# DVE's first turned vectors placed ahead of the second group's statistics, and its wait for modulation rows placed at their first use

## The chip, the cores and the metric

The kernel runs on one core of a Trainium2 chip. The metric is device time in microseconds, the median of the runs; lower is better. TensorE (PE) multiplies and transposes, DVE does row statistics, minima and element-wise work, ACT applies functions with a bias and a scale per partition, POOL and SP issue transfers, and POOL also does some element-wise work.

## What is computed

One transformer block with adaptive layer norm. Two conditioning vectors give six modulation vectors each: shift, scale and gate for attention (SA, CA, GA) and for the feed-forward part (SB, CB, GB).

```python
mod = (_silu(c) @ wmod).reshape(2, 6, 1, -1)
sa, ca, ga, sb, cb, gb = (mod[:, i] for i in range(6))
h = _layernorm(x) * (1 + ca) + sa
x = x + ga * attention(h)            # 16 heads of 32, causal
h = _layernorm(x) * (1 + cb) + sb
x = x + gb * ffn(h)                  # shared expert + 6 of 64 routed experts
```

`ga` and `gb` are first pushed away from zero, to at least 0.25 in size with their sign kept. x has 2 batches of 1024 rows of 512 numbers in float32.

## The kernel before, in words

The 2048 rows are 16 tiles of 128; four tiles make a group (g = 0 to 3, groups 0 and 1 are batch 0). Each engine has one program written out by hand, and semaphores join them; an engine runs its own program strictly in the order written.

**The first stage** makes the modulated, transposed rows hT. PE multiplies the conditioning vectors with wmod (`vector(n)`, L792), ACT copies each result to `mod_row` (`keep_vector`, L1107), DVE adds 1 to a scale or fixes a gate (`correct(n)`, L1335 to L1344). SA, CA and GA are needed with one number per partition, so PE turns them (`turn_vector(n)`, L806) and DVE keeps the turned form in modT (`keep_turned(n)`, L1349). The order of vectors is SA, CA, GA, CB, SB, GB, so `correct(1)` is the 1 + ca, and `turn_vector(1)` waits for it and for `keep_turned(0)`, because both turns use one PSUM bank.

For the rows, DVE takes the statistics of a group (`moments(g)`, L1312 to L1317), ACT the square root (`deviation_of(g)`, L1111), DVE then the reciprocal and the standardized rows in place (`standardize(g)`, L1322 and L1326). PE turns the standardized tiles (`turn_x(g)`, L818) into four banks, and ACT writes them to hT with modT's scale and shift (`modulate(g)`, L1121). PE's order at the start is `vector(0)`, `vector(1)`, `turn_vector(0)`, `turn_vector(1)`, `turn_x(0)`, `turn_x(1)`, then the eight projection pieces of the first attention step (`project`, L847 and L840), then `vector(2)`, `vector(3)`, `turn_x(2)`, `turn_x(3)`, `vector(4)`, `vector(5)`, `turn_vector(2)`. ACT's order is `deviation_of(0)`, `keep_vector(0)`, `keep_vector(1)`, `deviation_of(1)`, `modulate(0)`, `modulate(1)`, then its share of the projections.

**Attention** has eight steps, one for each batch and group of four heads, of which the first six run in a loop. A step has 32 units (a tile of queries of one head): PE makes scores (L862, mask L864), DVE the row minimum (`lows`, L1358), ACT the exponential (`exps`, L1132), PE transposes the result (L874), and DVE and ACT copy it in turn (L322). Between the units PE computes the projections of the next step; POOL splits them into two parts (L330, L332), and SP lays these out with 32 transfers (`lay_parts`, L346) before the next step begins.

**The modulation rows.** The vectors CB, SB and GB are needed with one number per column. SP copies them to all partitions with twelve transfers (`keep_mod_rows`, L604, into rowsB, semaphore rows_out), once the vectors are corrected, and waits for the last of them before it goes on. Their first use is `normalize(0, 0)`, in unit 19 of the last attention step; `beside(n)` puts such work of the next stage between the units of that last step (`boga`, L1497, in unit 8).

**Afterwards** come the output projection, the second layer norm and the routing for four groups, then the shared expert with the routed ones. There POOL adds each expert's rows into the output with transfers that follow one another.

DVE's program for the start is this, with the two places that the diff touches:

```python
moments(0); standardize(0)
moments(1); standardize(1)
correct(1); keep_turned(0); keep_turned(1)
...
dve.wait_ge(const_g, 7)
dve.wait_ge(rows_out, 16 * N_ROWS)
lows(0, 0); lows(0, 1)
```

Of the kernel before, what the change touches and what calls it, by code (L numbers as in the profile page):

```python
# [82 lines left out]
def build(nc, x, wqkv, bqkv, wo, bo, gatew, wgu, wd, shgu, shd, c, wmod, out):  # L83
# [9 lines left out]
    with ExitStack() as ctx:  # L93
# [3 lines left out]
        def sem(name):  # L97
            return ctx.enter_context(nc.semaphore(name))
# [60 lines left out]
        const_g = sem("const_g")  # L159
# [7 lines left out]
        rows_out = sem("rows_out")  # L167
# [19 lines left out]
        N_ROWS = len(ROWS) * B * B  # L187
# [386 lines left out]
        with nc.Block() as block:  # L574
# [713 lines left out]
            def _(dve):  # L1288
# [17 lines left out]
                def moments(g):  # L1306

                    tiles = range(g * GT, (g + 1) * GT)
                    row = slice(g * GT, (g + 1) * GT)
                    dve.wait_ge(x_in[g], 16)  # L1310
                    for t in tiles:
                        nc.vector.bn_stats(stats[:, t, :], xs1[g // HB][:, t % TB, :]).then_inc(ln_v, 1)  # L1312
                    dve.wait_ge(ln_v, g * N1 + GT)
                    for t in tiles:
                        nc.vector.bn_aggr(mv[:, t, :], stats[:, t, :]).then_inc(ln_v, 1)
                    dve.wait_ge(ln_v, g * N1 + 2 * GT)
                    nc.vector.tensor_scalar(var[:, row], mv[:, row, 1], EPS, None, ALU.add).then_inc(ln_var, 1)  # L1317

                def standardize(g):
                    row = slice(g * GT, (g + 1) * GT)  # L1320
                    dve.wait_ge(ln_std, g + 1)
                    nc.vector.reciprocal(rstd[:, row], std[:, row]).then_inc(ln_v, 1)  # L1322
                    dve.wait_ge(ln_v, g * N1 + N1)
                    for t in range(g * GT, (g + 1) * GT):
                        x_t = xs1[g // HB][:, t % TB, :]
                        nc.vector.tensor_scalar(x_t, x_t, mv[:, t, 0:1], rstd[:, t:t + 1],  # L1326
                                                ALU.subtract, ALU.mult).then_inc(xn_ready, 1)

                def correct(n):

                    m = MODS[n]
                    row = mod_row[:, m, :]
                    dve.wait_ge(mod_out, n + 1)
                    if m in (CA, CB):
                        nc.vector.tensor_scalar(row, row, 1.0, None, ALU.add).then_inc(mod_fix, 1)  # L1335
                    elif m in (GA, GB):

                        nc.vector.scalar_tensor_tensor(out=size, in0=row, scalar=-1.0, in1=row,
                                                       op0=ALU.mult, op1=ALU.max).then_inc(mod_fix, 1)
                        dve.wait_ge(mod_fix, FIXES[m] - 3)  # L1340
                        nc.vector.tensor_scalar(size, size, 0.25, None, ALU.max).then_inc(mod_fix, 1)
                        nc.vector.tensor_scalar(twice_pos, row, 0.0, 2.0, ALU.is_ge, ALU.mult).then_inc(mod_fix, 1)
                        dve.wait_ge(mod_fix, FIXES[m] - 1)
                        nc.vector.scalar_tensor_tensor(out=row, in0=twice_pos, scalar=1.0, in1=size,  # L1344
                                                       op0=ALU.subtract, op1=ALU.mult).then_inc(mod_fix, 1)

                def keep_turned(n):
                    dve.wait_ge(modT_mm, n + 1)
                    nc.vector.tensor_copy(modT[:, MODS[n], :, :],  # L1349
                                          psum[:, TURN_BANK[n], :].rearrange("p (k b x) -> p k b x", b=B, x=HALF)[:, :, :, 0])\  # L1350
                        .then_inc(modT_out, 1)


                def lows(it, n):
                    i, h = units[n]
                    dve.wait_ge(s_ready, it * NU + n + 1)

                    nc.vector.tensor_reduce(low[:, i % 2, h:h + 1], s_bank(n)[:, 0:(i + 1) * P], AX_X, ALU.min)\  # L1358
                        .then_inc(low_ready, 1)
# [27 lines left out]
                def add(it, t):  # L1387
                    row = xs[it % 2][:, t, :]
                    dve.wait_ge(x3_in[it % 2], (it // 2 + 1) * 16)
                    dve.wait_ge(yt_mm, it * GT + t + 1)  # L1390
                    nc.vector.tensor_tensor(row, row, psum[:, bank_of["ty", it, t], :], ALU.add).then_inc(x1_done, 1)
                    wait_alone(dve, x1_done, it * GT + t + 1)
                    nc.vector.bn_stats(stats3[:, t, :], row).then_inc(l2_v, 1)
                    if t < GT - 1:
                        return
                    wait_alone(dve, l2_v, it * N2 + GT)
                    for u in range(GT):
                        nc.vector.bn_aggr(mv3[:, u, :], stats3[:, u, :]).then_inc(l2_v, 1)
                    dve.wait_ge(l2_v, it * N2 + 2 * GT)
                    nc.vector.tensor_scalar(var3, mv3[:, :, 1], EPS, None, ALU.add).then_inc(l2_var, 1)  # L1400

                def normalize(it, t):
                    b = it // HB
                    if t == 0:
                        dve.wait_ge(l2_std, it + 1)
                        nc.vector.reciprocal(rstd3, std3).then_inc(l2_v, 1)
                        dve.wait_ge(l2_v, it * N2 + 2 * GT + 1)
                        if it:
                            dve.wait_ge(h2_out[it - 1], 16)
                            dve.wait_ge(h2t_mm, it * KD)  # L1410
                    nc.vector.scalar_tensor_tensor(out=x_mod[:, t % 2, :], in0=xs[it % 2][:, t, :],
                                                   scalar=mv3[:, t, 0:1], in1=rowsB[:, 0, b, :],
                                                   op0=ALU.subtract, op1=ALU.mult).then_inc(l2_v, 1)
                    dve.wait_ge(l2_v, it * N2 + 2 * GT + 2 + t)
                    nc.vector.scalar_tensor_tensor(out=h2[:, t, :], in0=x_mod[:, t % 2, :],
                                                   scalar=rstd3[:, t:t + 1], in1=rowsB[:, 1, b, :],
                                                   op0=ALU.mult, op1=ALU.add).then_inc(h2_ready, 1)
# [75 lines left out]
                def beside(n):  # L1493

                    if n == 8:
                        for b in range(B):
                            i_ = nc.vector.tensor_tensor(boga[:, :, b], boT[:, :], modT[:, GA, :, b], ALU.mult)  # L1497
                        nc.vector.memset(carry[:, :], 0.0)
                        nc.vector.memset(carry_bf[:, :], 0.0).then_inc(bg_ready, 1)
                        dve.wait_ge(bg_ready, 1)  # L1500
                    kind, it, t = BESIDE.get(n - 1, (None, 0, 0))
                    if kind == "ty":
                        add(it, t)
                    if 19 <= n < 23:
                        normalize(0, n - 19)
                    if n == 28:
                        pick(0, [0])
                    elif 30 <= n:
                        pick(0, [n - 29])
# [71 lines left out]

                moments(0)
                standardize(0)
                moments(1)
                standardize(1)
                correct(1)
                keep_turned(0)
                keep_turned(1)
                dve.wait_ge(small_in, 32)
                nc.vector.tensor_scalar(bqs, bq[:, 0, :], -SCALE, None, ALU.mult).then_inc(bqs_ready, 1)  # L1590
                dve.wait_ge(bqs_ready, 1)
# [10 lines left out]
                keep_turned(2)  # L1602
                for n in range(3, 6):
                    correct(n)
                dve.wait_ge(const_g, 7)
                dve.wait_ge(rows_out, 16 * N_ROWS)
                lows(0, 0)
                lows(0, 1)
                pairs(step)(dve)
# [131 lines left out]
```

## Time and profile before

| | |
|---|---|
| median of 3 runs | 1472.62 us (1471.13 to 1474.41) |
| profiled execution, its own time | 1482.92 us |
| its span, from the first to the last instruction | 1481.0 us |
| PE busy | 1368.0 us (92%) |
| PE weight loads busy | 959.2 us (65%) |
| DVE busy | 835.2 us (56%) |
| ACT busy | 602.2 us (41%) |
| POOL busy | 364.7 us (25%) |
| mean granted clock of PE | 0.969 |

Busy shares are means over stages with different limits. Durations below are of the profiled execution, whose time lies above the median of the runs. The granted clock is a share of full speed: 1.00 is 2.4 GHz and 0.50 is 1.2 GHz. The time of the start is read from the chain that ended last, which is followed back from the last instruction, each time to what released it.

### The profile page before, as it was taken

To read this page: it belongs to the slowest core of one execution; us is meant where nothing else is said; L and a number is where in the kernel's file an instruction comes from. 1 tells how busy PE (TensorE), PEld (TensorE's weight loads), DVE (VectorE), ACT (ScalarE), POOL (GpSimd) and SP (SyncE) were. 2 spreads that over 40 slices of the span, in tenths; PEclk is the share of its full clock that TensorE was granted. 3 is DMA by queue.
4 is the path that set the end of the run, shared out by engine and by line. 5 is a ranking of instruction groups with operands and counts; after the bars stand their busy time and mean duration, and the time that the engine had idled before them with its cause. 6 is when DMAs were issued, how large, how long until landed. Compare 5 with 4: busy or idle time off the path is not lost.

```text
span 1481.0 us, 25438 instructions
## 1 busy us (share of the span) xinstructions
PE 1368.0 (92%) x8884; PEld 959.2 (65%) x8884; DVE 835.2 (56%) x1672; ACT 602.2 (41%) x1317; POOL 364.7 (25%) x332
## 2 busy tenths in 40 slices
PE   6979989998999998957899799999999999999997
PEld 3446565655666664544689677777676677677676
DVE  3537555665656564677666136646555555655652
ACT  2336555664656564623322123323333323323321
POOL 0110202010110200006816633232332333223331
PEclk8989999999999999977899999999999999999999
DMA  8543414150524224234341459989989989998953
GB/s 312 120 96 80 101 46 101 51 115 18 114 62 90 73 58 161 86 117 159 129 116 16 134 134 333 341 258 342 332 227 340 327 259 307 332 317 245 343 139 37
DMA packets 83464, 257.88 MB, mean 174 GB/s; under 512 B 14208, under 2 KB 14592, under 8 KB 73984
## 3 DMA queue, kind: packets, MB, share of 16 engines
q1 hardware_dynamic: 61872, 212.77, 44.2%
q0 software_dynamic: 21456, 43.35, 13.8%
q8 instruction: 78, 1.28, 0.4%
q14 instruction: 58, 0.48, 0.1%
HBM read 186.99 MB, written 33.98 MB: 149 GB/s over the span
## 4 chain that ended last, share of the span: by engine, by line
PE 47%; DMA 34%; issue 8%; DVE 6%; POOL 3%; ACT 2%; SPq 1%; POOLq 0%; DVEq 0%; ACTq 0%
DMA out<-arena,slot_tok 29%; PE psum L847 12%; PE psum L874 7%; PE psum L862 6%; PE psum L887 5%; PE psum L931 4%; PE psum L1037 4%; PE psum L1072 3%; POOL slot_dram L740 2%; DMA out<-arena 2%; PE psum L1032 1%; PE psum L864 1%; PE psum L792 1%; PE psum L895 1%; DVE arena2b L1358 1%
## 5 line engine op out<-in xcount | busy, mean ns | idle before, releaser
L1032 PE MATMUL psum<-wbuf,arena 128*128 128x352 f32 x1024 | 324.1, 459 | 0.0
L1358 DVE TENSOR_REDUCE arena2b<-psum 128x1 f32<-128x128 f32 (+7 forms) x256 | 192.3, 754 | 171.4 <-PE psum L864 161.6
L1032 PEld LDWEIGHTS psum<-wbuf,arena 128*128 128x128 f32 x1024 | 189.2, 190 | 87.3 <-DMA wbuf<-wd 0.2
L1132 ACT ACTIVATE arena2b<-psum,arena2b 128x128 f32<-128x128 f32 (+7 forms) x256 | 189.8, 742 | 123.6 <-DVE arena2b L1358 118.2
L1273 ACT ACTIVATE arena<-psum 128x352 f32<-128x352 f32 x96 | 44.5, 464 | 465.4 <-PE psum L1032 309.7
L1631 DVE TENSOR_TENSOR guT_lo<-psum,guT_hi 128x256 fp32r<-128x256 f32 x192 | 59.2, 350 | 268.3 <-ACT guT_hi L1265 267.9
L778 POOL DMA_INDIRECT out<-arena,slot_tok x64 | 106.9, 1670 | 346.9 <-DMA out<-arena,slot_tok 285.2
L847 PE MATMUL psum<-hT,wg 128*128 128x512 f32 x384 | 184.5, 608 | 1.9 <-ACT arena2a L296 1.8
L874 PE MATMUL psum<-ident,arena2b 128*128 128x128 f32 x1152 | 173.7, 276 | 3.5 <-DVE arena2b L322 1.9
L862 PE MATMUL psum<-ks,qs 128*128 128x512 f32 (+3 forms) x384 | 151.4, 453 | 20.3 <-ACT arena2b L1132 12.0
L740 POOL DMA_INDIRECT slot_dram<-entry,dest_u x96 | 100.2, 1043 | 188.6 <-DVEq L103 160.0
L322 ACT COPY arena2b<-psum 128x512 f32<-128x512 f32 (+2 forms) x192 | 101.7, 530 | 88.3 <-PE psum L874 87.5
L874 PEld LDWEIGHTS psum<-ident,arena2b 128*128 128x128 f32 x1152 | 123.8, 142 | 10.2 <-DVE arena2b L322 4.0
L330 POOL CAST arena2a<-arena2a 128x512 fp32r<-128x512 f32 x28 | 17.1, 609 | 411.8 <-ACT arena2a L296 343.6
L1689 DVE TENSOR_TENSOR wd_lo<-wbuf,wd_hi 128x1024 fp32r<-128x1024 f32 (+1 forms) x128 | 116.2, 950 | 0.0
L862 PEld LDWEIGHTS psum<-ks,qs 128*128 128x128 f32 x384 | 64.5, 191 | 66.5 <-issue 48.3
L847 PEld LDWEIGHTS psum<-hT,wg 128*128 128x128 f32 x384 | 68.0, 195 | 56.4 <-issue 52.8
L1282 ACT CAST wd_hi<-wbuf 128x1024 fp32r<-128x1024 f32 (+1 forms) x128 | 100.8, 843 | 0.0
L322 DVE COPY arena2b<-psum 128x128 f32<-128x128 f32 (+3 forms) x192 | 92.6, 482 | 10.8 <-PE psum L874 10.5
L1653 DVE SCALAR_TENSOR_TENSOR arena<-psum,arena,rowsB 128x512 f32<-128x512 f32 x128 | 89.3, 737 | 5.5 <-issue 5.5
L1072 PE MATMUL psum<-wd_hi,guT_hi 128*128 128x512 f32 (+1 forms) x192 | 91.7, 477 | 0.0
L1037 PE MATMUL psum<-sh_hi,xeT_hi 128*128 128x352 f32 x256 | 87.4, 341 | 3.2 <-DVE xeT_lo L1620 3.2
(160 smaller groups left out, 2154.4 us busy)
## 6 DMA issues: line engine op xcount, KB each, us to landing
wbuf<-wgu SPq DMA_DIRECT2D x64, 1408.0 KB, 7.5
wbuf<-wd SPq DMA_DIRECT2D x64, 512.0 KB, 8.5
qs<-arena2a SPq DMA_DIRECT2D x124, 128.0 KB, 2.4
ks<-arena2a SPq DMA_DIRECT2D x124, 128.0 KB, 2.4
wbuf<-wd SPq DMA_DIRECT2D x64, 192.0 KB, 10.8
xs<-x SPq DMA_DIRECT2D x8, 1024.0 KB, 12.1
wm<-wmod SPq DMA_DIRECT2D x6, 1024.0 KB, 13.7
oT_dram<-arena2b SPq DMA_DIRECT2D x8, 512.0 KB, 3.0
```

What stands on the lines that cost most here:

```text
L322: ins = nc.scalar.copy(dst, src) if mine == 0 else nc.vector.tensor_copy(dst, src)
L740: pool.indirect_dma_start(out=slot_dram, out_offset=bass.IndirectOffsetOnAxis(ap=dest_u[it % 2][:, t, k:k + 1], axis=0), in_=entry[it % 2] ...
L778: pool.indirect_dma_start(out=out, out_offset=bass.IndirectOffsetOnAxis(ap=slot_tok[:, t:t + 1], axis=0), in_=dsc[m % AB], in_offset=None, ...
L847: last = nc.tensor.matmul(psum[:, p_bank(r, p), :], wg[:, k * 3 + part, :], hT[:, k, b * S + n * GN:b * S + (n + 1) * GN], start=(k == 0), ...
L862: nc.tensor.matmul(s[:, a:e], qs[b][:, h, i * P:(i + 1) * P], ks[b][:, h, a:e], start=True, stop=(e < w))
L874: last = nc.tensor.transpose(psum[:, BANKS[m % 2], (j - j0) * P:(j - j0 + 1) * P], prob[:, n % 4, j * P:(j + 1) * P], ident[:, :])
L1032: last = nc.tensor.matmul(psum[:, 2 + up, 0:F], xeT[m % 2][:, k, :], gu_of(wbuf[e % WB])[:, k, cols], start=(k == 0), stop=(k == KD - 1))
L1037: last = nc.tensor.matmul(psum[:, 2 + up, 0:F], xeT_parts[x][:, k, :], gu_of(sh_parts[q][w])[:, k, cols], start=(k == 0 and (x, w) == PROD ...
L1072: last = nc.tensor.matmul(psum[:, d_bank(m), :], guT_parts[n % 2][x][0:w, k, :], parts[y][0:w, k, :], start=(q == 0 and k == 0 and (x, y) ...
L1132: nc.scalar.activation(prob[:, n % 4, 0:w], s_bank(n)[:, 0:w], ACT.Exp, bias=low[:, i % 2, h:h + 1], scale=-1.0, accum_out=den[:, i % 2, h ...
L1358: nc.vector.tensor_reduce(low[:, i % 2, h:h + 1], s_bank(n)[:, 0:(i + 1) * P], AX_X, ALU.min)\
L1689: i_ = nc.vector.tensor_tensor(wd_parts[e % 2][1][0:rows, ks, :], wd_of(wbuf[e % WB])[0:rows, ks, :], wd_parts[e % 2][0][0:rows, ks, :].bi ...
```

## The change

DVE does `correct(1)`, `keep_turned(0)` and `keep_turned(1)` between `standardize(0)` and `moments(1)`. The two waits that stood in front of the first row minimum stand in `beside(8)`, in front of `boga`.

```diff
                 def beside(n):
                     if n == 8:
+                        dve.wait_ge(const_g, 7)
+                        dve.wait_ge(rows_out, 16 * N_ROWS)
                         for b in range(B):
@@
                 moments(0)
                 standardize(0)
-                moments(1)
-                standardize(1)
                 correct(1)
                 keep_turned(0)
                 keep_turned(1)
+                moments(1)
+                standardize(1)
                 dve.wait_ge(small_in, 32)
@@
                 for n in range(3, 6):
                     correct(n)
-                dve.wait_ge(const_g, 7)
-                dve.wait_ge(rows_out, 16 * N_ROWS)
                 lows(0, 0)
                 lows(0, 1)
                 pairs(step)(dve)
```

## Rows read from the trace of the kernel before

**Rows 1.** The chain that ended last, 0 to 100 us: start, duration, what.

```profile
30.87 20.62 PE psum L847 x48
...
78.84 2.39 DMA rowsB<-arena1a
```

**Rows 2.** DVE in order of time, 12 to 36 us: start, duration, what, count.

```profile
16.31 1.91 DVE L1326 TENSOR_SCALAR xs<-xs,arena1b 128x512 f32<-128x512 f32 x4
18.14 2.47 DVE L1312 BATCH_NORM_STATS2 arena1b<-xs 128x6 f32<-128x512 f32 x4
...
21.70 1.92 DVE L1326 TENSOR_SCALAR xs<-xs,arena1b 128x512 f32<-128x512 f32 x4
...
23.87 0.16 DVE L1349 COPY modT<-psum 128x8 f32<-128x8 f32 x1
```

**Rows 3.** PE in order of time, 16 to 33 and 60 to 90 us.

```profile
16.59 0.66 PE L806 MATMUL psum<-ident,arena1a 128*128 128x128 f32 x4
24.18 1.08 PE L806 MATMUL psum<-ident,arena1a 128*128 128x128 f32 x4 [6.93 <-DVE modT L1349]
...
71.98 0.23 PE L864 MATMUL psum<-mask_bf,ident_bf 128*128 128x128 bf16 x1
82.14 0.48 PE L862 MATMUL psum<-ks,qs 128*128 128x128 f32 x1 [9.93 <-ACT arena2b L1132]
```

**Rows 4.** DVE in order of time, 60 to 84 us.

```profile
73.21 0.69 DVE L1344 SCALAR_TENSOR_TENSOR arena1a<-arena1a 128x512 f32<-128x512 f32 x1
81.31 0.49 DVE L1358 TENSOR_REDUCE arena2b<-psum 128x1 f32<-128x128 f32 x2 [7.40 <-DMA rowsB<-arena1a]
```

**Rows 5.** Two stretches: length, busy PE, PEld, DVE, ACT, POOL, clock, DMA share, GB/s.

```profile
25.30:28.00 2.70, 2.70 (x14) 2.70 (x13) 0.24 (x2) 1.70 (x3) 0.00 (x0) 0.50 1.02 425
...
893.00:1481.00 588.00, 561.96 (x2496) 418.43 (x2494) 324.44 (x554) 191.06 (x416) 183.91 (x135) 1.00 0.90 279
```

**Rows 6.** ACT in order of time, 12 to 36 and 58 to 84 us.

```profile
15.97 1.26 ACT L1107 COPY arena1a<-psum 128x512 f32<-128x512 f32 x2
21.25 0.20 ACT L1111 ACTIVATE arena1b<-arena1b 128x4 f32<-128x4 f32 x1 [4.02 <-DVE arena1b L1317]
26.22 6.19 ACT L1121 ACTIVATE hT<-psum,modT 128x512 f32<-128x512 f32 x8 [4.76 <-PE psum L818]
...
71.45 1.28 ACT L1132 ACT_TABLE_LOAD   x1
```

**Rows 7.** Short stretches, PE alone: length, busy PE, granted clock, DMA share, GB/s.

```profile
19.00:19.50 0.50, 0.00 (x0) 0.73 1.02 377
...
29.00:29.50 0.50, 0.50 (x4) 0.53 1.19 492
...
73.50:74.00 0.50, 0.00 (x0) 0.85 0.91 205
...
87.00:87.50 0.50, 0.50 (x4) 0.50 0.00 0
87.50:88.00 0.50, 0.50 (x2) 1.00 0.00 0
```

**Rows 8.** SP's queue in order of time, 60 to 160 us.

```profile
71.86 7.58 SPq L604 DMA_DIRECT2D rowsB<-arena1a  x12
...
112.86 11.20 SPq L346 DMA_DIRECT2D ks<-arena2a  x16
```

**Rows 9.** The chain that ended last: projection blocks of two attention steps.

```profile
82.97 3.41 PE psum L847 x4
...
90.41 1.98 PE psum L847 x4
...
151.22 1.72 PE psum L847 x4
...
156.09 1.98 PE psum L847 x4
```

**Rows 10.** DVE in order of time, in the last attention step.

```profile
563.42 0.56 DVE L1358 TENSOR_REDUCE arena2b<-psum 128x1 f32<-128x384 f32 x1 [0.30 <-PE psum L864]
```

## The prediction

> **What bounds the kernel now.** I read the chain of waits first, from the start of the span to the first attention units, then DVE's own order of instructions at the two places the diff touches, then TensorE's and ACT's in the same stretches, and last the granted clock. The chain shows two places where DVE or a transfer holds everything. In the first, the start, it runs through DVE's statistics of both groups and the first turned vector, and only at 30.87 reaches the 48 matmuls of the first projections [rows 1]. In the second, the twelve copies of the modulation rows end the chain at 78.84 plus 2.39 us, and DVE's first row minimum follows [rows 1]. DVE's order says why: the turned vector's copy at 23.87 stands behind the second group's standardization of 21.70 [rows 2], though its input, the transposes of 16.59, was long there [rows 3]; and the first minimum at 81.31 had 7.40 us of idle DVE before it, ended by the row transfers [rows 4]. TensorE sat idle in both gaps: 6.93 us before 24.18 and 9.93 us before 82.14 [rows 3]. Behind that the work is a chain of TensorE steps, and from 893 on the DMA engines are 0.90 busy [rows 5].
>
> **Part one, the turned vectors go first.** Nothing is added or removed: one correction and two copies of DVE are moved ahead of one group's statistics. They issue no DMA, and pass no queue of SP or POOL. ACT had both modulation vectors copied at 15.97 + 1.26 = 17.23 [rows 6], so the correction can follow standardize(0) at 18.14, where moments(1) starts now [rows 2]. The first copy stood 23.87 - 21.70 = 2.17 us behind the start of a standardization; so it starts at 16.31 + 2.17 = 18.48 and ends 0.16 later, at 18.64. TensorE began its turn 0.15 us after that copy (24.03 to 24.18): now at 18.79. The turn takes 0.66 us at the full clock or 1.08 us at the half clock [rows 3].
>
> This is where the change adds a wait. The second copy, keep_turned(1), needs that turn, which ends at 19.45 or 19.87, and moments(1), standardize(1) and the scaled bias are queued behind it on DVE. It starts at 19.5 to 19.9, so moments(1) starts at 19.6 to 20.0 in place of 18.14, 1.5 to 1.9 us late. From the start of moments(1) to the end of standardize(1) it is 21.70 + 1.92 - 18.14 = 5.5 us [rows 2], as now, so they end at 25.1 to 25.5. Two others wait for that: TensorE's turn of the second group, and ACT, which has the deviation of group 1 queued ahead of modulate(0). That deviation comes at 21.25 plus 1.5 to 1.9, about 23, and four modulated pieces at 6.19 / 8 = 0.77 us each end at about 26.1 [rows 6], in time for the projections.
>
> TensorE turns group 0 beside the statistics and has 16 transposes left at 25.5. At the half clock one takes 2.70 / 13 = 0.21 us, by its weight loads [rows 5], so they end at 25.5 + 3.4 = 28.9, and the projections start 1.9 us earlier than the 30.87 of now. I take the half clock because TensorE would have stood idle for some 2 us before. In the rows the clock came back at 29.47 (29.00:29.50 is at 0.53 on the mean), 5.3 us after TensorE took up work at 24.18, and a second time at 87.5, again 5.3 us after 82.14 [rows 3, 7]. From 25.5 that gives 30.8: the projections' first 1.9 us run at the half clock and lose 0.95. **Part one gives 1.9 - 0.95, about 0.9 us.** Bounds: at the full clock throughout, the 16 transposes take half, 1.7 us, the projections start at 25.1 + 1.7 = 26.8 and the gain is 4.0 us; if the half clock lasts until 32.8 the gain is nil. A loss needs it longer still, and that is the rival below. I take 0.9 as the value nearest to the two rises in the rows.
>
> **Part two, the wait moves to its first use.** Two waits leave the front of the first minimum. Of these the one on the row transfers ended the 7.40 us; the one on POOL's constants is not what the row names. What is late next is DVE itself: the last correction runs from 73.21 to 73.90 [rows 4]. TensorE's scores were issued at 71.98 and take 0.23 [rows 3], and ACT's load of the exponential's table ends at 71.45 + 1.28 = 72.73 [rows 6]. So the minimum starts at 73.9. **Part two gives 81.31 - 73.90 = 7.4 us**; the rows leave little room about it.
>
> The copies themselves are not removed: SP issues them in 7.58 us from 71.86 and waits for them itself, as before, so no buffer is reused earlier, and they then lie beside the first units. Laying the next step's parts is the next thing on SP, ended at 112.86 + 11.20 = 124.06 [rows 8], while the next step's first projections are at 151 [rows 9]; that cover of over 25 us hides what they delay. If it were gone, the 7.58 us of issue would be back on the path. In the last step the two moved waits stand ahead of four small instructions, with the minima and copies of that step queued behind. That step's rows stand near 563 us, so their signals are over 480 us old there. Such a wait costs at least nothing; at most I put 0.1 us, and DVE idles 0.30 us for TensorE right behind [rows 10], which hides it; with that idleness gone, 0.1 us would count. I take nothing.
>
> **The clock behind part two.** TensorE's work stopped at 72.21 and its clock fell at 73.85, 1.65 us later; in the first gap it stopped at 17.25 and the clock fell at 19.23, 2.0 us later [rows 3, 7]. So from 82.14 on TensorE ran at the half clock for 5.3 us. What that cost: from the first to the third block of projection matmuls took 90.41 - 82.97 = 7.44 us there, and 156.09 - 151.22 = 4.87 us in the same place of the next step [rows 9]: 2.57 us. With the change TensorE restarts 0.83 us after the minimum as now (81.31 to 82.14), at 74.7, after 2.5 us of idleness. Bounds: nothing, where the clock has fallen by then and comes back as late as now; 2.6 us, where it doesn't fall, or is back at once. The fall would precede the restart by only 0.5 to 0.9 us, and a short fall need not cost as much as a long one: I take half, **1.3 us**.
>
> Here a rule weighs against the rows. The rows show the fall 1.65 and 2.0 us after the last work. The Trainium skill, in "TensorE: Matmul & The Clock Gate", section "Seeing it yourself", reports a run in which the clock fell 5.2 us after the last matmul. By that the clock term would be the whole 2.6 us in place of 1.3.
>
> **The sum:** 0.9 + 7.4 + 1.3 = 9.6 us. It is made against the profiled execution, 1482.92 us with a span of 1481.0, and gives 1473.3 there. That execution lies 10.3 us above the median of the runs, 1472.62, so I carry the difference over: 1463.0 us.
>
> **Rivals.** (a) *The clock holds through the short gaps.* Then part one gives 4.0, part two 7.4 and the clock 2.6: 14.0 us, 1458.6. For it: the gaps become 1.5, some 2 to 4, and 2.5 us, where they were 7 and 10. Against: both falls came within 2.0 us [rows 3, 7]. The Trainium skill's section "Seeing it yourself" in "TensorE: Matmul & The Clock Gate" would favour this one. (b) *The lead is given back later.* From 893 on the DMA engines are 0.90 busy and TensorE no longer sets the pace alone [rows 5]; if the transfers there kept the time of now, the result would be 1472.6. Against: their first data come from the stage before, and nothing in the code goes by absolute time. Seven of the 9.6 us would have to be lost. (c) *TensorE's half clock lasts through the first projections.* Place: the 48 matmuls of 20.62 us [rows 1], which now follow short bursts of transposes with a pause between. Each microsecond at the half clock costs half of itself; the lead in front of and behind them, 1.9 + 8.7 = 10.6 us, is used up when it lasts 21 us. Over the whole block it costs 20.6 us: 10 us slower, 1482.6. Against: both rises came 5.3 us after the restart. (d) *Only one part does what it says:* the rows' wait was the last of several and DVE is held at 73.9 by something hidden. The idle row names the transfers alone, and scores and table are ready by 72.7; without part two 0.9 us would be left, 1471.7.
>
> **Chances and range.** My forecast, a gain of 7 to 11.5 us: 0.74. Rival (a), 0.14. Rival (b) 0.06 and (d) 0.02, both no change that can be told. Rival (c), 0.04. A measurement of this kernel can tell some 0.2%, 2.9 us, from no change. So faster 0.88 (the forecast and a), same 0.08 (b and d), slower 0.04 (c). The unknown terms alone give 1472.6 - 14.0 = 1458.6 to 1472.6 - 7.4 = 1465.2; half the spread of the runs shown, 1471.13 to 1474.41, is 1.6 us, and a part of the lead lost on the way to the end adds at the upper side; both lower extremes together are unlikely: 1458 to 1468.
>
> **What the profile after would show.** Right: DVE's first modT copy near 18.5, the second near 19.7, moments(1) behind it; the first projection matmul near 29; the first minimum directly behind the last correction, with no idle row that names the row transfers; 7 to 8 us less between them; the start of the expert stage earlier by the same amount as the first attention unit. Wrong: standardize(1) later than 25.5, a first projection later than 30.9, a minimum that still waits, the clock at half after 35, or a lead at 100 us that is smaller at 890.

## The result and the profile after

| | before | after |
|---|---|---|
| median of 20 runs each | 1476.71 us (1463.19 to 1489.66) | 1469.26 us (1462.68 to 1481.87) |
| ratio, 95% interval | | 0.9955 (0.9934 to 0.9975) |
| profiled execution, span | 1481.0 us | 1463.8 us |

The changed kernel is faster by 0.25 to 0.66%, 3.7 to 9.7 us. The ratio leaves out the three slowest runs of before, which lie more than 1.5% above its fastest; over all twenty runs of each kernel the medians differ by 7.45 us and the means by 8.7. The forecast was 9.6 us and faster. But the forecast time, 1463.0 with a range of 1458 to 1468, misses the 1469.26: it stood on a median of before, 1472.62 from three runs (the first three of the twenty), that 20 runs put at 1476.71. The 17.2 us between the two profiled spans are no measure of the change either; the experiments show why.

The chain of waits of the changed kernel, over its first 100 us (start, duration, what), answers to [rows 1] and [rows 9]:

```profile
18.56 0.08 DVE modT L1349
18.64 0.14 issue
18.78 1.10 PE psum L806 x4
19.90 0.17 DVE modT L1349
...
25.52 3.60 PE psum L818 x16
29.12 20.62 PE psum L847 x48
...
72.07 0.29 DVE arena2b L1358
...
73.41 3.55 PE psum L847 x4
...
80.43 1.98 PE psum L847 x4
```

The first projections start at 29.12 in place of 30.87, the first row minimum at 72.07 in place of 81.31, and the third block of projections in attention at 80.43 in place of 90.41. The row transfers are gone from the chain. So 10.0 us are won by then: 1.75 at the first projections, 9.24 at the minimum.

DVE in order of time, 12 to 36 us and 56 to 84 us, beside [rows 2] and [rows 4]:

```profile
18.14 0.42 DVE L1335 TENSOR_SCALAR arena1a<-arena1a 128x512 f32<-128x512 f32 x1
18.47 0.16 DVE L1349 COPY modT<-psum 128x8 f32<-128x8 f32 x1
19.90 0.17 DVE L1349 COPY modT<-psum 128x8 f32<-128x8 f32 x1 [1.27 <-PE psum L806]
19.98 2.46 DVE L1312 BATCH_NORM_STATS2 arena1b<-xs 128x6 f32<-128x512 f32 x4
...
71.46 0.69 DVE L1344 SCALAR_TENSOR_TENSOR arena1a<-arena1a 128x512 f32<-128x512 f32 x1
72.07 0.48 DVE L1358 TENSOR_REDUCE arena2b<-psum 128x1 f32<-128x128 f32 x2
```

The first four start within 0.1 us of what the prediction worked out (18.14, 18.48, 19.5 to 19.9, 19.6 to 20.0). The minimum follows the last correction with no idle time; the 7.40 us row is gone. The idle 1.27 us ahead of the second copy is the wait that the change adds.

The granted clock of the changed kernel in short stretches, PE alone (length, busy PE, clock, DMA share, GB/s), beside [rows 7]:

```profile
18.50:19.00 0.50, 0.22 (x1) 0.68 1.04 385
...
22.00:22.20 0.20, 0.20 (x3) 0.78 1.04 410
...
25.40:25.60 0.20, 0.08 (x1) 0.75 0.98 410
...
28.50:29.00 0.50, 0.50 (x5) 0.59 1.06 442
29.00:29.50 0.50, 0.50 (x3) 1.00 1.07 442
...
72.50:73.00 0.50, 0.10 (x1) 1.00 0.93 209
...
73.20:73.40 0.20, 0.20 (x4) 0.72 1.05 246
...
76.50:77.00 0.50, 0.50 (x5) 0.80 0.98 205
```

The clock fell at 18.7, just ahead of the second turn, and came back at 22.1, 3.3 us after TensorE had taken up work at 18.78. It fell a second time at 25.5, as TensorE restarted on the second group after 2.76 us of idleness, and came back at 28.9, as those 16 transposes ended, so that the projections ran at the full clock from the first on (20.62 us). At the second place TensorE took up work at 72.90, after 2.44 us of idleness, and the clock was still full then; it fell only afterwards, at 73.3, stood at half in the first block of projections (3.55 us at 73.41, where 1.72 is usual) and came back at about 76.7.

SP's queue in order of time, 60 to 130 us, beside [rows 8]:

```profile
70.12 7.56 SPq L604 DMA_DIRECT2D rowsB<-arena1a  x12
79.47 0.33 SPq L667 DMA_DIRECT2D slot_dram<-empty  x1
...
102.88 10.95 SPq L346 DMA_DIRECT2D ks<-arena2a  x16
```

The twelve copies take as long as before, now beside the first units, and the next step's parts are laid by 113.83. The first output projection starts at 555.6 in place of 566.6 and the first routed matmul at 860.1 in place of 870.9: at the door of the routed stage the lead is 10.8 us. From there to the end of the span it is 610.1 us in the profile of before and 603.7 in that of after, with the same program.

### The profile page after: what moved, and what is told of

Read it like the earlier page. It is cut to its first block, busy times and chain, and to the rows that moved or that the text cites. A ratio compares the mean times of both kernels' runs of the same rounds, so it can differ in the third digit from the quotient of the medians.

```text
span 1463.8 us, 25438 instructions
## 1 busy us (share of the span) xinstructions
PE 1366.1 (93%) x8884; PEld 959.6 (66%) x8884; DVE 833.9 (57%) x1672; ACT 601.6 (41%) x1317; POOL 369.0 (25%) x332
## 4 chain that ended last, share of the span: by engine, by line
PE 58%; DMA 24%; issue 7%; DVE 6%; POOL 3%; ACT 2%; POOLq 0%; SPq 0%; DVEq 0%; ACTq 0%
DMA out<-arena,slot_tok 20%; PE psum L847 12%; PE psum L1032 7%; PE psum L874 7%; PE psum L1072 6%; PE psum L862 6%; PE psum L887 5%; PE psum L1037 4%; PE psum L931 4%; POOL slot_dram L740 2%; DMA out<-arena 2%; PE psum L864 1%; PE psum L1021 1%; PE psum L792 1%; PE psum L895 1%
## 5 line engine op out<-in xcount | busy, mean ns | idle before, releaser
L322 DVE COPY arena2b<-psum 128x128 f32<-128x128 f32 (+3 forms) x192 | 92.6, 482 | 10.8 <-PE psum L874 10.5
```

The costliest lines, as they stand in the source:

```text
L322: ins = nc.scalar.copy(dst, src) if mine == 0 else nc.vector.tensor_copy(dst, src)
```

## The experiments

Theory: the start gives some 10 us, both parts work each by itself, and all of it reaches the end; the routed stage only scatters the runs. Rival: the routed stage takes back a share, which would make the measured 6.6 us (0.0045 of 1476.7) the true size. All times are medians, with the ratio to runs of before on the same chip where it says something; the ratio is not the quotient of the two medians and can differ from it by 0.001.

**The first part alone.**

```diff
@@ attention's first minima, in the changed kernel
+                dve.wait_ge(const_g, 7)
+                dve.wait_ge(rows_out, 16 * N_ROWS)
                 lows(0, 0)
@@ beside(8)
-                        dve.wait_ge(const_g, 7)
-                        dve.wait_ge(rows_out, 16 * N_ROWS)
```

> The first part alone: DVE keeps the turned vectors ahead of moments(1), and the wait for the modulation rows stays in front of the first row minimum. If the start is worth what the two traces show (first projections at 29.12 in place of 30.87), the first minimum comes near 79.6 with a wait for the row transfers of about 7.4 us still in front of it, and the total falls by 1 to 3 us. If the stall of DVE behind the second turn cost as much as the move wins, the first projections come at 30.5 or later and the total does not fall.

1476.6 us against 1479.41, ratio 0.9982 (0.9955 to 1.0009): the total alone doesn't tell it from no change. The trace does. DVE in order of time, 66 to 82 us:

```profile
70.96 0.69 DVE L1344 SCALAR_TENSOR_TENSOR arena1a<-arena1a 128x512 f32<-128x512 f32 x1
79.04 0.49 DVE L1358 TENSOR_REDUCE arena2b<-psum 128x1 f32<-128x128 f32 x2 [7.39 <-DMA rowsB<-arena1a]
```

The minimum comes 2.27 us earlier than before, and the wait for the rows in front of it is whole, 7.39 us: SP's copies moved forward with everything else. The first projections start at 27.57 here, with 21.67 us for the block because its beginning ran at the half clock. The third block of projections comes at 87.65, 2.76 us earlier than before. The stall of DVE costs less than the move wins.

**The second part alone.**

```diff
@@ DVE's start, in the changed kernel
+                moments(1)
+                standardize(1)
                 correct(1)
                 keep_turned(0)
                 keep_turned(1)
-                moments(1)
-                standardize(1)
```

> The second part alone: DVE's order at the start is as before, the two waits stand at their first use. If the row transfers' wait was all that held the first minimum, the first projections stay near 30.9, the minimum comes at 73.8 to 73.9 and the total falls by 7 to 10 us. If something else held it, the minimum stays later than 75 and the total falls by less than 4 us.

1471.05 us against 1479.41, ratio 0.9942 (0.9918 to 0.9967), 8.4 us. The chain of waits, 20 to 80 us:

```profile
30.19 20.62 PE psum L847 x48
...
73.15 0.29 DVE arena2b L1358
...
74.49 2.57 PE psum L847 x4
```

From the end of the projections to the first minimum it is 73.15 - 50.81 = 22.34 us; before, by [rows 1, 4], 81.31 - 51.49 = 29.82. That is 7.48 us, the 7.4 of the prediction. The moved waits were all that held the minimum, and the idle row names the transfers. The two parts together, 2.8 + 8.4 us, make what the cuts below give for the whole, within the intervals.

**Without the 64 routed experts,** both kernels. The shared expert alone follows the attention; the routed experts' products and the loads of their weights are left out.

```diff
-        order = [("shared", t) for t in range(FIRST)]
-        for e in range(E):
-            order.append(("routed", e))
...
+        order = [("shared", t) for t in range(NT)]
```

> The kernel before without the 64 routed experts: the shared expert alone follows the attention, and no routed weights are loaded. This is the base for the next run. Time some 900 to 950 us, with a spread of the runs under 2 us if the spread of the whole kernel (1463 to 1490) comes from the routed stage, and of 10 us or more if it comes from the stages before.

> The changed kernel without the 64 routed experts. If the lead of the start is carried to the end of every stage before the routed experts, it is 9.5 to 11 us faster than the same cut of the kernel before. If the lead is given back between the first attention unit and the shared expert, it is less than 7 us faster.

971.58 us (969.59 to 973.44, five runs) and 963.19 us (960.52 to 963.94): 8.4 us between the medians, 9.2 between the means. The time lies above the 900 to 950 us expected. The spread of some 4 us lies between the two that had been named, far below the 27 us of the whole kernel. The 8.4 is between the two theories' numbers; it rules out that most of the lead is lost before the routed stage, and no more.

**The routed experts computed, their adds left out,** both kernels. The output lacks the routed part.

```diff
-                        pool.indirect_dma_start(
-                            out=out, out_offset=bass.IndirectOffsetOnAxis(ap=slot_tok[:, t:t + 1], axis=0),
-                            in_=dsc[m % AB], in_offset=None, compute_op=ALU.add,
-                            bounds_check=T - 1, oob_is_err=False).then_inc(added, 16)
+                        pool.dma_start(sink[m:m + 1, :], dsc[m % AB][0:1, :]).then_inc(added, 16)
```

> The kernel before with the 64 routed experts computed, but their results not added into the output: in place of each scatter-add one row goes to a scratch buffer. This is the base for the next run. If the runs' spread (1463 to 1490) comes from the scatter-adds, the runs lie within 4 us of each other, near 1455 to 1465; if it comes from elsewhere in the routed stage, they still lie 15 us or more apart.

> The changed kernel, with the same adds left out. If the lead of the start is carried through the experts' matrix work, it is 9 to 11 us faster than the same cut of the kernel before. If the routed stage takes the lead back by something other than the adds, it is less than 5 us faster.

1461.68 us (1461.43 to 1464.61, six runs) and 1451.54 us (1449.49 to 1453.63): **10.1 us**, with a spread of 3 to 4 us. Stretches of 100 us from the middle of the routed stage, PE alone, first of the kernel before as it is, then of its cut:

```profile
1000.00:1100.00 100.00, 96.77 (x427) 1.00 0.98 318
1100.00:1200.00 100.00, 93.88 (x391) 1.00 0.98 305
```

```profile
1000.00:1100.00 100.00, 100.00 (x446) 1.00 0.85 300
1100.00:1200.00 100.00, 100.00 (x431) 1.00 0.84 298
```

With the adds the DMA engines are 0.98 busy and TensorE waits 3 to 6 us in a hundred, now here, now there; without them TensorE is busy all through. So the scatter of the runs comes with the adds, and the lead passes the experts' matrix work whole. The cut also takes 16.6 of 257.9 MB off the DMA engines; whether the scatter comes from the adds' following one another or from their traffic is not shown. What the adds themselves do with a lead this cut can't show either.

**A standstill added** ahead of the first minimum.

```diff
+                dve.wait_ge(mod_fix, FIXES[GB])
+                for _ in range(120):
+                    nc.vector.memset(size, 0.0).then_inc(stall, 1)
+                    dve.wait_ge(stall, _ + 1)
                 lows(0, 0)
```

> The changed kernel with 120 dependent fills of a scratch row put on DVE in front of the first row minimum, some 60 to 75 us of standstill whose exact size its trace shows at the first minimum. If all time at this place is carried to the end, the total rises by the same amount, within 4 us. If the routed stage keeps a pace of its own, or takes up a share of a lead or lag, the total rises by less than 0.85 of it.

1552.36 us (1549.35 to 1557.38). PE in order of time, 66 to 160 us:

```profile
69.56 0.23 PE L865 MATMUL psum<-mask_bf,ident_bf 128*128 128x128 bf16 x1
151.35 0.47 PE L863 MATMUL psum<-ks,qs 128*128 128x128 f32 x1 [81.56 <-ACT arena2b L1133]
```

TensorE's restart is 151.35 - 72.90 = 78.5 us later than in the changed kernel. The total is 83.1 us above its 1469.26, and 71.4 above the runs of before beside it, which with a lead of 10 makes 81. Either is a little over 1 for 1, 2.9 us over by the second count and 4.6 by the first, where 4 had been allowed; 0.85 is ruled out. With its adds in place the routed stage takes nothing of a lag of this size, and keeps no pace of its own. That it takes nothing of a lead of 10 us is inferred from this, not shown.

**The changed kernel once more,** unedited.

> The changed kernel itself once more, on the chip and with the runs of before that the next kernels share. If its true gain is the 10 us of the cuts and the scatter of the adds only blurs it, the ratio's interval holds 0.9932 again; if the adds take back a share, the ratio stays at 0.9955 or above.

1469.94 us against 1482.99, ratio 0.9900 (0.9857 to 0.9943). The interval holds 0.9932 and ends just below 0.9955. The first interval ends at 0.9934, 9.7 us, just short of the 10.1 of the cuts. If both sets measure one gain, weighting them by the widths of their intervals gives an estimate of 0.9945 (0.9926 to 0.9963), 5.5 to 10.9 us. That holds the 10 us, and it doesn't exclude that a share of some us is taken back where the adds are.

**The second copy later,** so that DVE has the statistics to do while TensorE turns.

```diff
@@ DVE's start, in the changed kernel
                 keep_turned(0)
-                keep_turned(1)
                 moments(1)
+                keep_turned(1)
                 standardize(1)
```

> The changed kernel with keep_turned(1) between moments(1) and standardize(1), so that DVE does not stand still for TensorE's second turn. Theory: DVE's idle 1.27 us in front of that copy goes, standardize(1) ends near 24.2 in place of 25.5 and the first projections start near 27.8 in place of 29.1; the total is 0 to 2 us below the changed kernel's, less than the runs' spread lets the total show. Rival: TensorE's half clock sets the start of the projections, and they come at 28.7 or later all the same.

> The second copy later, with the routed experts' adds left out, to be set beside the changed kernel with the same cut (1451.54 us). Theory: DVE's 1.27 us of standstill and what the clock gives back make it 1.5 to 2.5 us faster. Rival: no difference over 0.5 us.

DVE in order of time in the whole kernel, 16 to 30 us:

```profile
18.33 0.16 DVE L1349 COPY modT<-psum 128x8 f32<-128x8 f32 x1
18.40 2.46 DVE L1312 BATCH_NORM_STATS2 arena1b<-xs 128x6 f32<-128x512 f32 x4
...
21.39 0.16 DVE L1349 COPY modT<-psum 128x8 f32<-128x8 f32 x1
```

The 1.27 us of idleness are gone, and the first projections start at 26.72, where 27.8 had been expected. The whole kernel gives 1468.93 us (1449.35 to 1471.56), which tells nothing beside the changed kernel. With the adds left out it is 1450.41 us, 1.1 below the changed kernel's cut: less than the 1.5 to 2.5 expected, more than the rival's 0.5. The two cuts ran on different chips and their runs overlap (1448.96 to 1452.19 and 1449.49 to 1453.63), so the total doesn't tell it from nothing. In its trace the third block of projections comes at 77.32, where the changed kernel's two cuts have 78.21 and 80.28.

**TensorE's gaps filled** with products that nobody reads, on top of the second copy later, in two sizes.

```diff
                 turn_vector(0)
+                fill(3)          # 1 in the short fills
                 turn_vector(1)
                 turn_x(0)
+                fill(7)          # 3 in the short fills
                 turn_x(1)
...
                 scores(0, 0, 1)
+                fill_late(5)     # 2 in the short fills
                 pairs(step)(pe)
```

> The second copy later, as in the run before of that name, and TensorE fills its idle gaps with matmuls whose result nobody reads: 3 after the first turn, 7 between the two groups' turns, 5 behind the first two scores. Theory: the clock stays at 1.00 from the first turn on, the first projections start near 26.0 and take 20.6 us, and the first block of projections in attention takes 1.7 us in place of 3.6; 4 to 6 us less than the changed kernel, ratio 0.988 to 0.991. Rival: the fills delay the turns or the first scores, and the total is the same as without them.

> The second copy later and the fills, with the adds left out. Theory: 4 to 6 us faster than the changed kernel with the same cut, by which the half clock's share of the start is measured (2 to 4 us beside the run without fills). Rival: the fills give nothing, and it stands within 1 us of the run without fills.

The rival held: 1466.83 us, and 1451.55 us without adds, nothing below the 1451.54 and 1.1 above the cut without fills. The whole kernel's ratio, 0.9903, lies in the 0.988 to 0.991 that the theory had named, but the changed kernel beside it has 0.9900. I had counted 0.43 us a product; the trace has two instructions of 0.43 for each. PE in order of time in the cut, 14 to 32 us:

```profile
17.00 2.74 PE L797 MATMUL psum<-wm,arena1b 128*128 128x512 f32 x6
19.58 0.60 PE L814 MATMUL psum<-ident,arena1a 128*128 128x128 f32 x4
20.01 1.91 PE L826 MATMUL psum<-ident,xs 128*128 128x128 f32 x16
21.76 6.17 PE L797 MATMUL psum<-wm,arena1b 128*128 128x512 f32 x14
27.77 1.91 PE L826 MATMUL psum<-ident,xs 128*128 128x128 f32 x16
```

The clock stays at full, 16 transposes take 1.91 us where they took 3.60, but the seven fills run on to 27.8, when the second group had been ready since 24. The five later ones hold up attention too: from the end of the projections to the first block in it are 25.31 us, 1.64 more than in the changed kernel's cut below. With sizes that fit:

> The second copy later, with fills that fit into TensorE's gaps (1, 3 and 2 multiplications of 0.86 us each, where there were 3, 7 and 5), adds left out. Theory: the clock stays at 1.00, no turn is late, the first projections start near 26.0, the first minimum comes near 69.0 and the first block of projections behind it takes 1.7 to 1.9 us; 2.5 to 4.5 us faster than the changed kernel with the same cut beside it. Rival: the clock falls all the same or the fills delay the turns again, and it is less than 1.5 us faster.

> The same with the adds in place, a whole kernel. Theory: 12.5 to 15 us below the kernel before, ratio 0.990 to 0.992, blurred by the adds' scatter. Rival: not below the changed kernel, 0.993 or above.

> The kernel before without the routed experts' adds, again, on the chip of the run above. If the cut measures the lead and not a chip, it stands 9 to 11 us above the next run; 1460 to 1465 us.

> The changed kernel with the same cut, again: 9 to 11 us below the run above, 1450 to 1454 us. If the first pair's 10.1 us was one chip's, the difference is under 8 or over 12 us.

Without adds, on one chip: before 1461.87 us (1457.53 to 1463.28), changed 1451.53 (1451.10 to 1453.17), with short fills 1447.07 (1445.85 to 1447.80). So the lead is 10.3 us here and was 10.1 on the first chip, and the second copy and the fills add 4.5. The chains of the changed kernel's cut and of the one with short fills:

```profile
28.90 20.66 PE psum L845 x48
...
71.89 0.30 DVE arena2b L1356
...
73.23 3.58 PE psum L845 x4
...
80.28 1.98 PE psum L845 x4
```

```profile
26.20 20.62 PE psum L855 x48
...
69.15 0.30 DVE arena2b L1369
...
70.49 1.86 PE psum L855 x4
...
75.81 1.98 PE psum L855 x4
```

2.7 us are won up to the minimum, and 1.7 more between the first and the third block, 5.32 us in place of 7.05. The 2.7 are not shown to be the fills' work: the second copy later without fills had its projections at 26.03 and its minimum at 68.97 in its cut's trace, with the clock at full there too. In its whole kernel the projections took 21.48 us; in both traces with short fills they took 20.62. The 4.5 are the upper end of what was expected. The whole kernel with short fills takes 1462.86 us, ratio 0.9914 (0.9883 to 0.9945), 11.2 us below before. By the cut it is the fastest that ran; its ratio is as expected, its gain by the medians is below the 12.5 to 15 us, and its interval doesn't part it from the changed kernel.

## Why the prediction was wrong, point by point

**The step that failed is the last one, the base and its spread.** The sum was carried to 1472.62, a median of three runs, and the range got "half the spread of the runs shown, ... 1.6 us". Twenty runs of the same kernel go from 1463 to 1490, with a median of 1476.7, and other sets gave 1474.0 to 1483.0. From 1476.7 the forecast would have been 1467.1, 2.2 below the measured median, and a range as wide, 1462 to 1472, would have held it. I put the 10.3 us between profile and median down as an offset of that execution; it was ordinary scatter, as 1482.92 lies well inside the twenty runs. The cuts without the routed adds show where the scatter comes from: over seven of them the spread is 2 to 6.5 us.

**The gain** was forecast as 9.6 us. Two pairs of cuts give 10.1 and 10.3; whole kernels give 3.7 to 9.7 and, a second time, 8.4 to 21 us. The forecast fits the cuts and lies just within the first interval. That it comes so near to the lead of 10.0 us in the traces is in part luck: part one was too small by 0.85 us and the clock term too large by 0.6, and the two errors nearly cancel.

**Part one** was undersized: 1.75 us in the trace, against 0.9. The copies, the stall of 1.27 us and the late statistics came as worked out, and the projections at 29.12 against 28.9. The term for the half clock in the projections, 0.95 us, was nil in this execution: the clock came back 3.4 us after TensorE took up work at 25.52, not 5.3. In four of the seven traces with the new order of DVE it was paid, 0.94 to 1.20 us (1.05 in the run with the first part alone, 21.67 in place of 20.62). From DVE's first statistics to the end of the projections these seven take 36.4 to 37.6 us, mean 36.9, and five traces with the old order 37.8 to 39.1, mean 38.6. So part one is worth 1.7 us on the mean, and single pairs scatter by a microsecond about it.

**Part two** was right: 7.5 us against 7.4, shown alone by the second experiment. What came next was the last correction, as said, and the copies found their cover on SP.

**The clock term** of 1.3 us was too large: first to third block took 7.02 us, 0.4 less than before, and 0.3 more came from TensorE's quicker first scores, 0.7 in all. In the changed kernel's first cut without adds it took 5.35 us, all but 0.03 of what the clock can give by the short fills' 5.32; in the seven other traces with the wait moved and neither fills nor the standstill it took 6.98 to 7.05. The mechanism was not as worked out: the fall didn't come 1.65 to 2.0 us after the last work but 2.8 us after it (70.46 to 73.3), behind the restart. How much it costs changes with the execution. The upper bound was too high as well: the short fills, at full clock all through, took 5.32 us, so the clock could give 2.1 of the 7.44, and the 4.87 of the next step was not the right measure.

**The rivals.** (a), the clock holding through the short gaps, came true in places. In the profiled execution of the changed kernel it did not: the turn at 18.78 took 1.10 us and the block at 73.41 took 3.55, both half clock. In the six other traces with the new order of DVE (the second copy not later) the turn took 0.64 or 0.65 us, at the full clock; the second group's 16 transposes, 1.91 us at the full clock, took 2.45 to 3.68 in all seven. At the second place the clock held in one trace, that of the changed kernel's first cut without adds, through an idleness of 2.43 us. Short stretches there (length, busy PE, clock, DMA share, GB/s):

```profile
26.20:26.40 0.20, 0.20 (x4) 0.60 0.88 369
...
73.00:74.00 1.00, 1.00 (x3) 1.00 0.92 203
```

The Trainium skill's run in "TensorE: Matmul & The Clock Gate", section "Seeing it yourself", had the fall 5.2 us after the last matmul. The traces of before and after have it 1.4 to 2.8 us after the last work. In that cut it came at 26.24, 5.2 us after the work that ended at 21.01, with TensorE at work again from 24.91. The measurements decide: neither the prediction's 2 us nor the 5.2 holds for every execution.

(b), the stage keeping its old time, is ruled out by the standstill and by the whole kernels' intervals; a share given back at the adds is not, as said above. (c), the half clock through the projections, did not come: where it reached into them it cost at most 1.20 of 20.62 us. (d): both parts act, each alone by its trace, the first too small for its total to tell.

Open stays why the lead is 10.0 us at the third block and 10.8 at the first routed matmul, and why the first set of whole kernels gives its low end for a gain that the cuts put at 10. For the second there are the scatter, and the means of all twenty runs, which put it at 8.7.

## What to carry to other kernels

Where a wait stands in the front of an engine's in-order program, ask which instruction first needs it; the one row "idle 7.40, ended by the transfers" was worth its full length. Where a kernel ends in a stage that scatters its runs by 20 us, take that stage's scatter out of both versions and compare the cuts: 10 us then stand out of a spread of 2 to 6. Such a cut doesn't say what the part left out does with the gain; the whole kernel has to be measured beside it. And give a forecast against a base whose spread is known: a median of three runs was 4 us off.

## What the runs showed of the hardware

TensorE's clock fell 1.65 and 2.0 us after the last work in one execution, 1.4, 2.7 and 2.8 us in another of nearly the same program, and 5.2 us in a third, where TensorE was at work again by then. It came back 5.3 us after new work twice in the first, 3.3, 3.4 and 3.8 us in the second. The same cut of the same kernel took 5.35 us and 7.05 us for the same blocks in two executions. A price for the clock taken from one trace is a sample. And a float32 product of 128x512 counted as two instructions of 0.43 us, so that a fill for a gap has to be counted at 0.86.
